# A transformer layer on eight cores: GpSimd pauses for VectorE's small splits, two weight pieces change engine, and four lists are put in another order

## The chip, the cores and the metric

The kernel runs as one program on all 8 cores of one Trainium2 chip. The metric is the device time in microseconds (us) of the slowest core. The time before is the median of three runs; one further execution was recorded by the hardware profiler, and every row shown here is of that one, of its slowest core (core 6) unless a line names another.

## What is computed

```python
x = x + _layernorm(attention(_layernorm(x), Wq, Wk, Wv, Wo))   # 2 x 512 x 512, 32 heads, 8 KV heads, causal, rotary
x = x + _layernorm(ffn(_layernorm(x), w_gate, w_up, w_down))
# attention: probs = softmax(q k^T / 4), out = probs v, then out @ Wo.T
# ffn: gate = x/128 @ w_gate.T; up = x/128 @ w_up.T; inter = silu(gate) * up        (512 -> 1376)
#      inter_q = int8(trunc(inter * 128)); down = inter_q @ w_down.T; int8(trunc(down * 128))
```

All inputs are float32. There is no gather and no traffic between cores: each core computes 128 rows of the output.

## The kernel before

Four cores share a sequence of 512 positions; each has 128 query rows and computes K and V for all 512. The order of the work is written out by hand, one instruction list for each engine, and the engines meet through semaphores.

**Front.** SyncE issues all loads on one queue: block 0 of x, the identity and the mask (`tab`), block 1 of x, wk, blocks 2 and 3 of x, the rotary tables, the core's own rows, wq, wv, the four chunks of the gate and up weights (`gu_raw`, with Wo behind the second) and, when the projections have read the space, the down weights (`wd_raw`, line 314). VectorE takes the statistics of each block of x and centres it (lines 524 to 528), TensorE transposes it and projects K, Q and V.

**Maxima.** Scores are computed twice. A first pass (`max_products`, line 831, and `max_mask`, line 839) gives scores of which VectorE takes the row maxima: six reductions for each of four pairs of KV heads (line 596), then the *split of the maxima* of that pair, a cast of 8 columns (line 604) and a subtraction (line 605), which turn them into a high and a low part. `max_split` counts these splits. TensorE transposes the parts (line 929), ScalarE copies them into `qT` (line 444), and the second pass (`score_products`, line 861, `score_mask`, line 867) gives scores with the maximum taken off, of which ScalarE takes the exponent (line 450). `ATTENTION` (lines 86 to 94) is TensorE's order and `SCALAR` (lines 102 to 108) ScalarE's: ("S", j, i) and ("E", j, i) are the score and the exponent of unit i of pair j, ("SM", ...) a score beside a maximum unit, ("T", j) the transposes of the maxima, ("V", half, kb) the product with V (line 878), ("O", half) the copy of that product (line 455) and its transposes (line 734), ("OT", half) the transposes of the normalised output (line 888), ("W", half, cols) a quarter of the Wo product (line 900). For each half VectorE divides by the sums (`rden`, line 633; `o_nat`, line 637) and copies the transposed output (`oT`, line 623; ScalarE has one of the four copies, line 435).

**Weights.** Each float32 weight is used as a high part (a cast to the matmul's format) and a low part (raw less high). The gate and up weights lie in 16 pieces `gu<chunk><k>`, of 768 columns in chunks 0 and 1, 704 in chunk 2 and 512 in chunk 3; the down weights in `wd0` to `wd3`, the first three of 1536 columns and the last of 1024. ScalarE makes the high parts of all gu pieces (`high`, line 386), five of them between exponents (`BETWEEN`, line 101). GpSimd makes the low parts of the first eight, each in three instructions of 256 columns (line 355), as soon as the high part is there. VectorE makes the low parts of the last eight (`low`, line 613) and both parts of the down weights (`split_wd`, lines 617 and 613). The high parts of the last eight lie over `probs0`, so they wait until the first half's product with V has read it.

**Norm and FFN.** The statistics of the Wo product (line 646), ScalarE's square root (line 363), the normalised sum `x2n` (line 660), its transposes and its high part `x2h` (line 466) lead into the gate and up products (line 972), chunk by chunk, with the rounding on VectorE between them, the transposes of the rounded values (line 981) and the down product (line 988). `keep_warm` (line 782) issues matmuls on zeros whose result nobody reads: two before the second half of the Wo product (`WARM_WO`), ten behind it.

## Time and profile before

| | |
|---|---|
| median of three runs | 94.67 us (94.64 to 94.86) |
| the profiled execution, its own time | 94.91 us |
| its span, core 6 | 92.9 us |
| spans of the eight cores | 91.1 to 92.9 us |
| busy: TensorE matmul, VectorE, ScalarE, GpSimd | 78.1 us (84%), 70.6 us (76%), 49.6 us (53%), 28.1 us (30%) |
| chain of waits that ended last: TensorE, ScalarE, VectorE, DMA | 60%, 18%, 7%, 6% |

The span runs from the first to the last instruction; 2.0 us of the execution's own time lie around it. Shares of busy time are averages over stages with different limits. What a stage is worth is read from the chain of waits and from the time lines of the engines in that stage. The granted clock of TensorE is full until TensorE has finished its work.

### The profile page before, as it was taken

The page shows a single profiled execution, that of the slowest core. Times are in us where ns is not written, and L with a number is a line of the kernel's source. Part 1 is how long each engine was busy: PE and PEld are TensorE (multiplying, and loading weights), DVE is VectorE, ACT ScalarE, POOL GpSimd, SP SyncE. Part 2 cuts the span into 40 slices and gives each one's busy share as a digit, 9 for nine tenths or more (in the row PEclk, how much of TensorE's full clock was granted, in tenths as well). Part 3 has the DMA queues.
Part 4 walks back from the last instruction along what each step waited for, and adds up shares of the span by engine and source line. Part 5 has one row for each costly group of instructions (what it writes and reads, how often), then busy time and mean ns, then how long its engine had stood idle before and what let it go on. Part 6 is the DMA issues. An engine that isn't in the chain of part 4 may idle for free.

```text
span 92.9 us, 1483 instructions; the slowest of 8 cores (91.1 to 92.9 us)
## 1 busy us (share of the span) xinstructions
PE 78.1 (84%) x530; PEld 59.5 (64%) x531; DVE 70.6 (76%) x167; ACT 49.6 (53%) x92; POOL 28.1 (30%) x45
## 2 busy tenths in 40 slices
PE   4994999999996999999979879969999999985000
PEld 1351998898794576733654376629999999974000
DVE  4616989978669999880999965889999998435930
ACT  5013545439999699967798275935512321443100
POOL 7950089300499999442900000000000000000000
PEclk9999999999999999999999999999999999999655
DMA  0989999999899999971000000000000000000030
GB/s 6 249 170 308 341 340 302 339 349 318 319 369 340 324 362 343 372 279 49 0 0 0 0 0 7 0 0 0 0 0 0 0 7 0 0 0 0 0 116 0
DMA packets 2599, 13.02 MB, mean 140 GB/s; under 512 B 288, under 2 KB 800, under 8 KB 1696
## 3 DMA queue, kind: packets, MB, share of 16 engines
q1 hardware_dynamic: 2448, 12.80, 42.4%
q10 hardware_dynamic: 144, 0.13, 0.4%
q8 instruction: 4, 0.07, 0.3%
q14 instruction: 3, 0.02, 0.1%
HBM read 12.66 MB, written 0.26 MB: 139 GB/s over the span
## 4 chain that ended last, share of the span: by engine, by line
PE 60%; ACT 18%; DVE 7%; DMA 6%; issue 2%; SPq 1%; DVEq 0%; ACTq 0%
PE ps L972 16%; PE ps L739 10%; DMA x<-x 6%; PE ps L988 6%; PE ps L861 6%; PE ps L878 6%; ACT guh L386 4%; PE ps L734 3%; ACT guh_late L386 3%; PE ps L831 3%; ACT qT L400 2%; PE ps L766 2%; ACT probs L450 2%; PE ps L900 2%; PE ps L867 2%
## 5 line engine op out<-in xcount | busy, mean ns | idle before, releaser
L355 POOL TENSOR_TENSOR gul<-gu_raw,guh 128x256 fp32r<-128x256 f32 x24 | 17.4, 768 | 11.6 <-ACT guh L386 11.6
L596 DVE TENSOR_REDUCE mx<-ps 128x1 f32<-128x512 f32 (+3 forms) x24 | 13.3, 593 | 2.3 <-PE ps L839 2.0
L450 ACT ACTIVATE probs<-ps 128x384 f32<-128x384 f32 (+1 forms) x24 | 11.7, 531 | 2.7 <-PE ps L867 2.6
L861 PE MATMUL ps<-qT,kT 128*128 128x256 f32 (+2 forms) x32 | 10.9, 393 | 0.1
L782 PE MATMUL ps<-warm 128*128 128x512 bf16 x31 | 8.9, 439 | 1.4 <-POOL warm L322 1.3
L831 PE MATMUL ps<-kT,qT 128*128 128x512 f32 (+2 forms) x24 | 9.0, 396 | 0.3 <-ACT qT L400 0.2
L861 PEld LDWEIGHTS ps<-qT,kT 128*128 128x128 f32 x32 | 5.4, 190 | 3.5 <-ACT probs L450 2.3
L972 PE MATMUL ps<-gul,x2h 128*128 128x384 f32 (+2 forms) x32 | 7.6, 319 | 0.0
L613 DVE TENSOR_TENSOR wdl<-wd_raw,wdh 128x1536 fp32r<-128x1536 f32 (+1 forms) x4 | 6.9, 1728 | 0.1
L782 PEld LDWEIGHTS ps<-warm 128*128 128x128 bf16 x32 | 3.4, 110 | 5.5 <-issue 2.1
L386 ACT ACTIVATE guh<-gu_raw 128x768 fp32r<-128x768 f32 x8 | 6.6, 842 | 0.0
L878 PE MATMUL ps<-probs,vone 128*32 128x512 f32 (+3 forms) x64 | 5.8, 445 | 0.6 <-ACT probs L450 0.6
L988 PE MATMUL ps<-wdh,qT 128*128 128x256 f32 (+1 forms) x22 | 5.7, 295 | 0.5 <-ACT qT L474 0.5
L483 ACT ACTIVATE f_y<-ps,gate_scale 128x384 f32<-128x384 f32 (+2 forms) x4 | 2.2, 548 | 7.1 <-PE ps L972 7.1
L613 DVE TENSOR_TENSOR gul<-gu_raw,guh_late 128x704 fp32r<-128x704 f32 (+1 forms) x8 | 5.9, 782 | 0.0
L867 PE MATMUL ps<-identb,maskb 128*128 128x128 bf16 (+1 forms) x24 | 5.9, 248 | 0.0
L617 DVE CAST wdh<-wd_raw 128x1536 fp32r<-128x1536 f32 (+1 forms) x4 | 4.1, 1030 | 2.4 <-DMA wd_raw<-wd 2.4
L839 PE MATMUL ps<-maskb,identb 128*128 128x128 bf16 (+1 forms) x24 | 5.8, 242 | 0.0
L972 PEld LDWEIGHTS ps<-gul,x2h 128*128 128x128 f32 x32 | 5.5, 189 | 0.0
L988 PE MATMUL ps<-wdl,qT 128*128 128x256 f32 (+1 forms) x22 | 5.4, 282 | 0.0
L343 POOL MEMSET kT<- 4x2048 f32 (+1 forms) x2 | 3.6, 1797 | 5.9 <-DVE x L528 5.8
L363 ACT ACTIVATE sd<-mv,epsc 128x1 f32<-128x1 f32 x8 | 2.3, 290 | 5.7 <-DVE mv L516 5.7
(108 smaller groups left out, 180.8 us busy)
## 6 DMA issues: line engine op xcount, KB each, us to landing
gu_raw<-gu SPq DMA_DIRECT2D x2, 1536.0 KB, 16.4
wd_raw<-wd SPq DMA_DIRECT2D x1, 2816.0 KB, 16.7
gu_raw<-gu SPq DMA_DIRECT2D x1, 1408.0 KB, 24.6
x<-x SPq DMA_DIRECT2D x4, 256.0 KB, 6.1
wq<-wq SPq DMA_DIRECT2D x1, 1024.0 KB, 9.5
wo_raw<-wo SPq DMA_DIRECT2D x1, 1024.0 KB, 21.0
gu_raw<-gu SPq DMA_DIRECT2D x1, 1024.0 KB, 27.5
wk<-wk SPq DMA_DIRECT2D x1, 256.0 KB, 6.2
```

The costliest lines, as they stand in the source:

```text
L355: ins = pool.tensor_tensor(lo[:, cols], raw[:, cols], hi[:, cols], ALU.subtract)
L386: act.activation(hi, raw, ACT.Copy).then_inc(w_hi[name], 1)
L450: act.activation(probs[half][:, 2 * pair + e, o:end], ps[:, S_BANK[n % len(S_BANK)], 0:end - o], ACT.Exp, scale=float(SCALE)).then_inc(exp ...
L596: dve.tensor_reduce(mx[j][:, qb, heads[0]:heads[-1] + 1], bank(max_bank(u))[:, 0:(qb + 1) * P * len(heads)].rearrange("p (e n) -> p e n", ...
L613: dve.tensor_tensor(lo, raw, hi, ALU.subtract).then_inc(w_lo[name], 1)
L739: ins = pe.matmul(where, lhs(k), w[:, k, cols], start=(k == 0), stop=(k == KD - 1))
L782: pe.matmul(bank(WARM_BANK), warm[:, 0:P], warm[:, :], start=True, stop=True)
L831: pe.matmul(blocks(max_bank(u), n * len(heads)).rearrange("p (e k) q -> p e k q", k=n), qT[:, j, qb * P:(qb + 1) * P], kT[:, j, heads[0]:h ...
L861: pe.matmul(dst, kT[:, j, e, kb * P:(kb + 1) * P], src, start=(kb < TB - 1), stop=False, skip_group_check=True)
L878: ins = pe.matmul(ps[2 * HD * i:2 * HD * (i + 1), PV_BANK, kb * P:S], vone[:, kb, g, :], probs_of(half, kb)[:, i, :], start=(kb == 0), sto ...
L972: ins = pe.matmul(ps[:, GU_BANK[c % 2][which], 0:CHUNKS[c]], a[:, k, :], gu_at(w, c, k, which), start=(i == 0), stop=(i == len(PRODUCTS) - 1))
L988: ins = pe.matmul(ps[:, DN_BANK[half], 0:D // 2], qT2[0:m, i, :], w[0:m, i, WIDE[half]], start=(i == 0 and w is wdh), stop=(i == NBLK - 1 ...
```

## The change

- GpSimd waits, before every second of its eight pieces, for a split of the maxima: for the first before gu01, the second before gu03, the third before gu11, the fourth before gu13.
- VectorE makes both parts of gu20 and gu21, before wd0; their high parts have a place of their own (`guh_mid`), so they wait for nothing but the load. ScalarE no longer makes them. The high part of gu13 comes one exponent earlier.
- VectorE splits wd3 where it made the low parts of gu20 and gu21, no longer in the FFN. The low part of gu23 moves from between the two statistics of the Wo product to behind the second norm's scale.
- ScalarE makes the high parts of gu32 and gu33 behind the second norm instead of before the first.
- TensorE: the last product with V goes ahead of the first output transposes, the second output transposes ahead of the second quarter of the Wo product, and the two warm matmuls there are gone.
- SyncE: block 1 of x is issued ahead of the identity and the mask.
- One copy of the identity and of the mask instead of two, read twice where two were read; GpSimd makes two casts fewer.

```diff
-WARM_LOAD, WARM_WO, WARM_NORM = (17, 3, 0, 0), 2, 10
+WARM_LOAD, WARM_NORM = (17, 3, 0, 0), 10
...
-ATTENTION += [("V", 1, 1), ("V", 1, 2), ("OT", 0), ("V", 1, 3), ("O", 1), ("W", 0, 0), ("W", 0, 1)]
+ATTENTION += [("V", 1, 1), ("V", 1, 2), ("V", 1, 3), ("OT", 0), ("O", 1), ("W", 0, 0), ("OT", 1), ("W", 0, 1)]
...
-LATE_ALONG = 2
+GU_MID = GU_LATE[0:2]
...
-BETWEEN = {(0, 1): "gu11", (1, 1): "gu12", (2, 1): "gu13", (3, 0): "gu20", (3, 1): "gu21"}
+BETWEEN = {(0, 1): "gu11", (1, 1): "gu12", (2, 0): "gu13"}
...
+        guh_mid, _ = place("guh_mid", [P, 2 * 2 * CHUNKS[EARLY]], F32R)
...
             sp.dma_start(x[:, 0, :], x_in[0]).then_inc(x_loaded[0], 16)
+            sp.dma_start(x[:, 1, :], x_in[1]).then_inc(x_loaded[1], 16)
             sp.dma_start(tab[:, T_EYE:T_END], tables[:, T_EYE:T_END]).then_inc(eye_loaded, 16)
-            sp.dma_start(x[:, 1, :], x_in[1]).then_inc(x_loaded[1], 16)
...
-            for name in GU_EARLY:
+            for n, name in enumerate(GU_EARLY):
+                if n % 2:
+
+                    pool.wait_ge(max_split, (n + 1) // 2)
...
-            for name in GU_LATE[LATE_ALONG:KD]:
+            for name in GU_LATE[2:KD]:
                 high(name)
             copy_oT()
             act.preload_act_table(ACT.Sqrt)
-            for name in GU_LATE[KD:]:
+            for name in GU_LATE[KD:KD + 2]:
                 high(name)
             root(LN1)
...
             act.preload_act_table(ACT.Silu)
+            for name in GU_LATE[KD + 2:]:
+                high(name)
...
+            for name in GU_MID:
+                split(name)
             for half in range(2):
-                for name in (("wd0", "wd1"), ("gu20", "gu21"))[half]:
-                    (low if half else split_wd)(name)
+                for name in (("wd0", "wd1"), ("wd3",))[half]:
+                    split(name)
...
-                    if n == LN1 and i == 0:
-                        low("gu23")
...
-            for name in GU_LATE[KD:]:
+            for name in GU_LATE[KD - 1:]:
                 low(name)
...
-                if c < 2:
-                    split_wd(f"wd{2 + c}")
+                if c == 0:
+                    split("wd2")
...
-                pe.matmul(blocks(max_bank(u), TB)[:, qb:(qb + 1) * len(heads):qb + 1, :], identb[:, 0, :],
-                          maskb[:, 0:len(heads), :], start=False, stop=True, skip_group_check=True).then_inc(max_psum, 1)
+                pe.matmul(blocks(max_bank(u), TB)[:, qb:(qb + 1) * len(heads):qb + 1, :], identb[:, :],
+                          maskb[:, :].unsqueeze(1).broadcast_to([P, len(heads), P]), start=False, stop=True, skip_group_check=True).then_inc(max_psum, 1)
...
             pe.wait_ge(mt_copied, NPAIR)
-            o_transposes(1)
-            keep_warm(WARM_WO)
             for cols in range(2):
                 output(1, cols)
```

VectorE, from the centring of its own rows to the second half's `o_nat` (`wd_raw`, `wdh`, `wdl` are the raw, high and low down weights, `gu_raw`, `guh_late` or `guh_mid`, `gul` those of the gate and up weights). Before:

```order
L608 TENSOR_SCALAR own<-own,mv 128x512
L617 CAST wdh<-wd_raw 128x1536
L613 TENSOR_TENSOR wdl<-wd_raw,wdh 128x1536
L617 CAST wdh<-wd_raw 128x1536
L613 TENSOR_TENSOR wdl<-wd_raw,wdh 128x1536
L633 RECIPROCAL rden_106<-ps 128x16
L637 TENSOR_TENSOR o_nat_92<-ps,rden_106 128x4x64 x2
L613 TENSOR_TENSOR gul<-gu_raw,guh_late 128x704 x2
L623 COPY oT_67<-ps 64x4x2x32 x2
L633 RECIPROCAL rden_107<-ps 128x16
L637 TENSOR_TENSOR o_nat_93<-ps,rden_107 128x4x64 x2
```

The same stretch with the change (wd3 has 1024 columns):

```order
L615 TENSOR_SCALAR own<-own,mv 128x512
L624 CAST guh_mid<-gu_raw 128x704
L620 TENSOR_TENSOR gul<-gu_raw,guh_mid 128x704
L624 CAST guh_mid<-gu_raw 128x704
...
L642 RECIPROCAL rden_107<-ps 128x16
L646 TENSOR_TENSOR o_nat_93<-ps,rden_107 128x4x64 x2
L624 CAST wdh<-wd_raw 128x1024
L620 TENSOR_TENSOR wdl<-wd_raw,wdh 128x1024
L630 COPY oT_68<-ps 64x4x2x32 x2
L642 RECIPROCAL rden_108<-ps 128x16
L646 TENSOR_TENSOR o_nat_94<-ps,rden_108 128x4x64 x2
```

Four instructions on gu20 and gu21 now stand ahead of wd0, and the two on wd3 stand where two on gu20 and gu21 stood.

TensorE, from the last products with V to the warm matmuls. Before:

```order
L878 MATMUL ps<-probs_69,vone 32x256 x4
L888 MATMUL ps<-tab,o_nat_92 128x128 x4
L878 MATMUL ps<-probs_69,vone 32x128 x4
L734 MATMUL ps<-tab,pv_sb_91 128x128 x4
L900 MATMUL ps<-wo_raw,oT_67 128x256 x4
L888 MATMUL ps<-tab,o_nat_93 128x128 x4
L782 MATMUL ps<-warm 128x512 x2
L900 MATMUL ps<-wo_raw,oT_68 128x256 x4
```

With the change:

```order
L886 MATMUL ps<-probs_70,vone 32x256 x4
L886 MATMUL ps<-probs_70,vone 32x128 x4
L896 MATMUL ps<-tab,o_nat_93 128x128 x4
L741 MATMUL ps<-tab,pv_sb_92 128x128 x4
L908 MATMUL ps<-wo_raw,oT_68 128x256 x2
L896 MATMUL ps<-tab,o_nat_94 128x128 x4
L908 MATMUL ps<-wo_raw,oT_68 128x256 x2
L908 MATMUL ps<-wo_raw,oT_69 128x256 x4
```

The last product with V no longer stands behind the transposes that need `o_nat` of the first half, and half of the first Wo product stands behind the second output transposes, where the warm matmuls were.

## Rows read from the trace of the kernel before

**Rows 1.** Chain of waits, in order of time: start us, us, what.
```profile
30.88 0.60 ACT qT L444
...
47.72 0.67 ACT guh_late L386
...
53.17 0.60 ACT pv_sb L455
...
58.43 2.19 ACT guh_late L386 x4
```

**Rows 2.** Time line of VectorE, splits of the maxima: start, duration, line, operation.
```profile
28.19 0.68 DVE L604 CAST ms<-mx 128x8 fp32r<-128x8 f32 x1
...
32.82 0.19 DVE L604 CAST ms<-mx 128x8 fp32r<-128x8 f32 x1
...
41.07 0.17 DVE L604 CAST ms<-mx 128x8 fp32r<-128x8 f32 x1
...
41.36 0.48 DVE L608 TENSOR_SCALAR own<-own,mv 128x512 f32<-128x512 f32 x1
```

**Rows 3.** Time line of GpSimd, the low parts of the first eight pieces.
```profile
24.58 12.54 POOL L355 TENSOR_TENSOR gul<-gu_raw,guh 128x256 fp32r<-128x256 f32 x18 [7.28 <-ACT guh L386]
...
43.52 2.82 POOL L355 TENSOR_TENSOR gul<-gu_raw,guh 128x256 fp32r<-128x256 f32 x3 [2.98 <-ACT guh L386]
```

**Rows 4.** Time line of VectorE, 44 to 62 us.
```profile
44.21 1.54 DVE L617 CAST wdh<-wd_raw 128x1536 fp32r<-128x1536 f32 x1 [2.37 <-DMA wd_raw<-wd]
...
47.88 0.95 DVE L617 CAST wdh<-wd_raw 128x1536 fp32r<-128x1536 f32 x1
...
50.53 0.25 DVE L633 RECIPROCAL rden<-ps 128x16 f32<-128x16 f32 x1
...
51.49 1.68 DVE L613 TENSOR_TENSOR gul<-gu_raw,guh_late 128x704 fp32r<-128x704 f32 x2
53.09 0.87 DVE L623 COPY oT<-ps 64x256 f32<-64x256 f32 x2
...
54.87 0.76 DVE L637 TENSOR_TENSOR o_nat<-ps,rden 128x256 f32<-128x256 f32 x2
...
59.53 0.42 DVE L646 BATCH_NORM_STATS2 stats<-ps 128x6 f32<-128x256 f32 x1
...
61.10 0.48 DVE L660 SCALAR_TENSOR_TENSOR x2n<-away,rstd,own 128x256 f32<-128x256 f32 x1
```

**Rows 5.** Time line of VectorE on core 1, where the down weights landed early.
```profile
42.65 0.96 DVE L617 CAST wdh<-wd_raw 128x1536 fp32r<-128x1536 f32 x1 [1.03 <-DMA wd_raw<-wd]
...
49.35 0.25 DVE L633 RECIPROCAL rden<-ps 128x16 f32<-128x16 f32 x1
```

**Rows 6.** Time line of VectorE, the split of wd3 in the FFN.
```profile
74.47 0.68 DVE L617 CAST wdh<-wd_raw 128x1024 fp32r<-128x1024 f32 x1
75.18 1.23 DVE L613 TENSOR_TENSOR wdl<-wd_raw,wdh 128x1024 fp32r<-128x1024 f32 x1
```

**Rows 7.** Time line of TensorE: score products, Wo product, the FFN's second transposes.
```profile
45.33 0.48 PE L861 MATMUL ps<-qT,kT 128*128 128x256 f32 x2
...
54.37 1.89 PE L900 MATMUL ps<-wo_raw,oT 128*128 128x256 f32 x8
56.10 0.60 PE L888 MATMUL ps<-tab,o_nat 128*128 128x128 f32 x4
...
57.22 1.99 PE L900 MATMUL ps<-wo_raw,oT 128*128 128x256 f32 x8
...
75.36 0.34 PE L981 MATMUL ps<-identb,q_int 128*128 128x128 bf16 x3
```

**Rows 8.** Time line of VectorE, statistics of blocks 1 and 2 of x.
```profile
7.61 0.69 DVE L524 BATCH_NORM_STATS2 stats<-x 128x6 f32<-128x512 f32 x1 [2.51 <-DMA x<-x]
...
8.96 0.69 DVE L524 BATCH_NORM_STATS2 stats<-x 128x6 f32<-128x512 f32 x1
```

**Rows 9.** The load of block 2 of x (issued at 2.58 us): time to landing.
```profile
DMA to landing us min/median/max: 6.3/6.3/6.3
```

More of the change, by code:

```diff
@@ L183, in layer_kernel @@
         warm, _ = place("warm", [P, D], BF16)
-        identb, _ = place("identb", [P, 2, P], BF16)
-        maskb, _ = place("maskb", [P, 2, P], BF16)
+        identb, _ = place("identb", [P, P], BF16)
+        maskb, _ = place("maskb", [P, P], BF16)
         epsc, _ = place("epsc", [P, 1], F32)
@@ L268, in weight @@
                 hi = guh[:, o:o + n] if i < EARLY else guh_late[:, o - first:o - first + n]
+                if name in GU_MID:
+                    hi = guh_mid[:, o - first:o - first + n]
                 return gu_raw[:, o:o + n], hi, gul[:, o:o + n]
@@ L332, in _ @@
             pool.wait_ge(eye_loaded, 16)
-            for i in range(2):
-                pool.tensor_copy(identb[:, i, :], identf).then_inc(masks_ready, 1)
-                pool.tensor_copy(maskb[:, i, :], tab[:, T_MASK:T_END]).then_inc(masks_ready, 1)
+            pool.tensor_copy(identb[:, :], identf).then_inc(masks_ready, 1)
+            pool.tensor_copy(maskb[:, :], tab[:, T_MASK:T_END]).then_inc(masks_ready, 1)
             pool.wait_ge(xn_ready, TB)
             pool.wait_ge(kt_zeroed, 1)
-            pool.wait_ge(masks_ready, 4)
+            pool.wait_ge(masks_ready, 2)
             for n, (rows, value) in enumerate(((slice(MROW, MROW + MROWS), 1.0), (slice(MROW, MROW + 2), 0.0))):
@@ L613, in low, with split @@
                 dve.tensor_tensor(lo, raw, hi, ALU.subtract).then_inc(w_lo[name], 1)
-            def split_wd(name):
+            def split(name):
                 dve.wait_ge(load_of(name), 16)
@@ L692, in _ @@
                                              op1=ALU.mult).then_inc(prod_done, 1)
-                split = []
+                cuts = []
                 for i, cols in enumerate(halves(n)):
                     dve.wait_ge(prod_done, 2 * c + i + 1)
-                    split.append(truncated(f, cols, f["y"][:, cols]))
-                rounded = [step(away_from_zero(f, cols, after)) for cols, after in zip(halves(n), split)]
+                    cuts.append(truncated(f, cols, f["y"][:, cols]))
+                rounded = [step(away_from_zero(f, cols, after)) for cols, after in zip(halves(n), cuts)]
                 for cols, after in zip(halves(n), rounded):
@@ L821, in max_waits @@
                     pe.wait_ge(kt_dve, 4)
-                    pe.wait_ge(masks_ready, 4)
+                    pe.wait_ge(masks_ready, 2)
                 if u >= len(MAX_BANK):
@@ L866, in score_mask @@
                 k, n = S_BANK[(j * SU + i) % len(S_BANK)], len(PARTS[i // 2])
-                pe.matmul(blocks(k, TB)[:, 0:2 * n - 1:2, :], maskb[:, 0, :], identb[:, 0:n, :], start=False, stop=True,
+                pe.matmul(blocks(k, TB)[:, 0:2 * n - 1:2, :], maskb[:, :],
+                          identb[:, :].unsqueeze(1).broadcast_to([P, n, P]), start=False, stop=True,
                           skip_group_check=True).then_inc(score_psum, 1)
@@ L980, in q_transposes @@
                 for i, (o, n, _) in enumerate([b for b in BLOCKS if b[2] == c]):
-                    ins = pe.matmul(ps[0:n, QT2_BANK[c % 2], i * P:(i + 1) * P], q_int[:, o:o + n], identb[:, 0, :],
+                    ins = pe.matmul(ps[0:n, QT2_BANK[c % 2], i * P:(i + 1) * P], q_int[:, o:o + n], identb[:, :],
                                     start=(i == 0), stop=True, skip_group_check=True)
```

## The prediction

> **What bounds the kernel now.** I read the spans of the cores first: they end close together, and from the maxima on their time lines have the same distances between instructions, so one core stands for all. Then the chain of waits. Up to 45 us it names mostly TensorE, but ScalarE sets the start of the score products: its copy of the first maxima starts at 30.88 directly behind the high part of gu10, and nothing ahead of that on ScalarE is touched by the change. Behind 45 us the chain names ScalarE twice where the change works: the high part of gu20 between two exponents (47.72, with gu21 behind it), and the copy of the second product with V at 53.17, which stood behind the first output transposes. At 58.43 come four high parts ahead of the square root [rows 1]. From 62.6 us to the last product TensorE runs without a gap worth naming. So a gain can only come from 45 to 62 us, and the time lines of VectorE and GpSimd tell whether it arrives.
>
> **What VectorE and GpSimd do to each other.** The two small instructions of a split take 0.17 us when GpSimd rests (the fourth split, 41.07) and 0.68 when it works (the first, 28.19) [rows 2]. GpSimd's 18 first instructions take 12.54 us, 0.69 each [rows 3]. So an instruction of VectorE that reads and writes SBUF waits until GpSimd's current one is through, and then has its turn. Large instructions pay as well: on core 1, where the down weights came early, VectorE needs 49.35 - 42.65 = 6.70 us for wd0 and wd1 while GpSimd makes its last three pieces; undisturbed, one piece takes 50.53 - 47.88 = 2.65 [rows 4, 5], two take 5.30. Three meetings cost 1.40, 0.47 each.
>
> **The change, part by part.**
>
> *GpSimd.* gu00 runs from 24.58 to 26.7. Then it waits for the first split, which starts at 28.19 [rows 2] and, alone, is done by 28.6. Six instructions of 0.69 [rows 3] bring it to 32.8; the second split starts at 32.82 [rows 2] and finds it resting: done by 33.2. Six more end at 37.4. The third split, due half a microsecond before, meets the last of them and is done at 37.7, about 0.3 us later than now; TensorE's order leaves the transposes behind it that much, so nothing is lost. Six more end at 41.9. The fourth split starts at 41.07 and now meets gu12: it ends at 42.0 and not at 41.4. TensorE needs it only behind the scores of the next pair, but VectorE's own queue moves: the centring of its rows (0.48) [rows 2] ends at 42.3. The first split, 1 us earlier, gains nothing, since ScalarE's copy waits for ScalarE [rows 1]. Behind the waits on GpSimd stand only its own pieces; TensorE wants them in the FFN, 18 us behind the last.
>
> *VectorE up to the first `o_nat`.* It had been idle for 2.37 us until the down weights landed at 44.2 [rows 4]. That gap takes gu20 and gu21. No row shows a cast of 704 columns. Its bounds are the 512 columns of the centring, 0.48 [rows 2], and the 1024 columns of wd3, 0.68 [rows 6]; the line through 1024 and 1536 columns (0.68, 0.95) [rows 4, 6] gives 0.51, and I take that. A low part of 704 columns takes (53.09 - 51.49) / 2 = 0.80 [rows 4]. With a step of 0.03 between cast and low part this is 2 x 1.34 = 2.68 us. gu13 now falls into it on GpSimd (it waits for the fourth split): three meetings, 1.40 [rows 5]. So gu20 and gu21 end at 42.3 + 4.1 = 46.4, later than the down weights land. wd0 and wd1 follow undisturbed, 5.30, to 51.7, where the first `rden` started at 50.53 [rows 4]: **1.2 us late**.
>
> *VectorE up to the second `o_nat`.* `rden` and `o_nat` take 51.49 - 50.53 = 0.96 [rows 4]; then wd3, 0.68 + 1.23 less 0.05 where they overlap = 1.86 [rows 6], in place of 1.60 for two low parts; the two copies of 0.87 less 0.1 of overlap [rows 4]; again `rden` and `o_nat`, 1.05 up to their end. Sum: 51.7 + 0.96 + 1.86 + 0.8 + 1.05 = 56.4, and it was 54.87 + 0.76 = 55.6 [rows 4].
>
> *ScalarE and TensorE.* Without gu20 and gu21 the exponents of the last pair come 0.7 us earlier, and with the last product with V ahead of the output transposes (0.59) the copy at 53.17 [rows 1] would come at 51.9, 1.24 us earlier. VectorE takes that away: the first output transposes wait for `o_nat` at 52.7, the first Wo product for VectorE's copies at 55.4. The second output transposes start at 56.45 instead of 56.10; behind them stand 0.46 of themselves and the second quarter, (56.10 - 54.37) / 2 = 0.87 [rows 7], which covers VectorE's and ScalarE's copies. The second half's product starts at 57.8 instead of 57.22 [rows 7]: **0.56 late**. The two warm matmuls that go were in a wait and cost nothing.
>
> *First norm.* The Wo product ended at 57.22 + 1.99 = 59.21 [rows 7], and its second statistic started only at 59.53 [rows 4], behind the low part of gu23, which is gone from there: 0.28 won. ScalarE's square root stood behind four high parts until 60.6 [rows 1], 0.2 past the variance; two of them are gone: 0.2 won. So `x2n`, 61.10 now [rows 4], comes **0.1 us late**.
>
> *FFN.* VectorE has one more low part (0.80) ahead of the first rounding, of which 0.29 is idle time now: 0.5 late there and at the second rounding. The rounded values of chunk 1 were ready where wd3's cast starts, 74.47 [rows 6], and TensorE uses them at 75.36 [rows 7]: 0.9 of cover, 0.4 is left; gone, it would cost what exceeds it. wd3's 1.86 are gone behind that. The high parts of gu32 and gu33, 0.55 each by the row of four [rows 1], lie behind a table load while ScalarE waits for the first products.
>
> *Front.* Block 1 of x was waited for until 7.61; but block 2 lands at 2.58 + 6.3 = 8.9, and its statistics started at 8.96 [rows 8, 9]. With the same bytes ahead of it, block 2 stays: the gain is 0.1 us at most, 0.08 taken. The identity comes later; block 0's transposes may be 2 us late before they meet block 2's. The casts that go stood in idle time. A repeated block costs TensorE nothing: one of the two score products of 256 columns already streams such an operand, and both take 0.48 [rows 7].
>
> *Sum.* 0.1 late in the norm, 0.08 early in front: zero. On the profiled execution, 92.9 us of span and 2.0 around it, that is 94.9; the median of the runs is 0.24 lower: **94.7 us**.
>
> **A rule beside the rows.** The rows put each meeting at 0.47 us on average [rows 4, 5]. The Trainium skill ("SBUF — State Buffer", "Who interferes with whom") calls the port pair that VectorE shares with GpSimd an exclusive lock: the one that issues second waits for the other's whole instruction. The rows agree that they take turns; by the whole instruction of 0.69 the sum would be the first rival's, by the rows it is the forecast's.
>
> **The rivals.**
>
> *The meetings cost more (slower).* If each of VectorE's instructions meets a whole one of GpSimd, 0.69 [rows 3] instead of 0.47, three meetings cost 2.07 and not 1.40. All of it lies on VectorE's queue from 42 to 56 us, so `rden` comes at 52.4 and the time is 95.4. For it: the small instructions pay up to 0.5 of 0.69 [rows 2]. Against: core 1's sum [rows 5]. It decides once the first `rden` starts later than 51.9. Chance 0.22; another 0.03 for the FFN's cover being too thin.
>
> *GpSimd is out of the way (faster).* If the fourth split and gu20, gu21 meet nothing, `rden` starts at 51.7 - 0.6 - 1.4 = 49.7; then VectorE's queue is 2.0 us earlier, TensorE's own order allows it (the copy of the second product with V at 51.9), and the time is 94.7 - 1.9 = 92.8. With half of that, 93.8. For it: it is what the idle 2.37 us [rows 4] promise. Against: GpSimd has 24 instructions of 0.69, and the pauses move the last ones to 42 to 44 us. Chance 0.27, most of it near the half, and 0.03 for a front that gives more than 0.28.
>
> *The pauses do not do what they say.* Two of four splits still meet GpSimd. That is in the forecast, and a split that meets nothing gives only what stands in the rival before.
>
> **How the numbers follow.** A measurement of this kernel can tell 0.3%, 0.28 us, from no change. Forecast, within that: 0.45. Faster 0.27 + 0.03 = 0.30, slower 0.22 + 0.03 = 0.25. The range reaches from half of the faster case, 93.8, to just under the slower one, 95.3; the cast's bounds (-0.06 to +0.34 on two) lie within.
>
> **What would show it.** Right: the first `rden` near 51.7, no idle time of VectorE from 42 to 56 us, GpSimd's last instruction past 44, the first split at 0.17 us, the second half's Wo product 0.4 to 0.7 us later against the fourth split than now, blocks 2 and 3 of x where they were. Wrong: VectorE idle ahead of the down weights or of the second `rden`, or a gap in TensorE behind 62 us.

## The result and the profile after

With the change the kernel takes 95.94 us (median of 4 executions, 95.59 to 96.21) against 94.66 for the kernel before on the same chip: a ratio of 1.0136, 95% interval 1.0098 to 1.0175. It is **slower**, by less than 2% but with the whole interval above 1; 94.7 was forecast, with a range from 93.8 to 95.3. On another chip the ratio was 0.9975 (r1_change_again, below), no difference that can be told. Why both hold is part of the answer.

The ratio leaves out executions in which one die (cores 0 to 3, or 4 to 7) ends over 1% behind the other; the effect found here can itself do that, so below the single executions are looked at too.

The page of the profiled execution (96.21 us); of its eight cores, number 3 ended last:

```profile
span 94.3 us, 1481 instructions; the slowest of 8 cores (90.9 to 94.3 us)
PE 81.3 (86%) x529; PEld 61.9 (66%) x529; DVE 71.6 (76%) x169; ACT 48.4 (51%) x90; POOL 27.9 (30%) x43
...
PEclk9999999999999999999999965589999999999996
...
PE 53%; DVE 24%; ACT 9%; DMA 7%; issue 2%; SPq 2%; DVEq 0%
```

Three things are new. The granted clock dips to half in the slices at 54 to 61 us; before it was full until TensorE had finished. VectorE has 24% of the chain, 7% before. And the cores no longer end together. Span and mean granted clock of each core:

```profile
core 0: 90.9 us, clock 0.981
...
core 3: 94.3 us, clock 0.954
...
core 5: 91.6 us, clock 0.963
...
core 7: 92.5 us, clock 0.963
```

**Where it goes slow.** TensorE's time line on core 3, with the wait ahead of an instruction and what ended it in brackets:

```profile
53.12 0.63 PE L896 MATMUL ps<-tab,o_nat 128*128 128x128 f32 x4 [1.31 <-DVE o_nat L646]
53.58 0.60 PE L741 MATMUL ps<-tab,pv_sb 128*128 128x128 f32 x4
55.67 2.07 PE L908 MATMUL ps<-wo_raw,oT 128*128 128x256 f32 x4 [1.49 <-DVE oT L630]
57.54 1.06 PE L896 MATMUL ps<-tab,o_nat 128*128 128x128 f32 x4
```

The same on core 0:

```profile
54.81 1.13 PE L908 MATMUL ps<-wo_raw,oT 128*128 128x256 f32 x4 [1.49 <-DVE oT L630]
55.99 0.63 PE L896 MATMUL ps<-tab,o_nat 128*128 128x128 f32 x4
56.45 2.76 PE L908 MATMUL ps<-wo_raw,oT 128*128 128x256 f32 x12
```

Core 3 waits 1.31 us for `o_nat` and 1.49 us for `oT`, core 0 1.36 and 1.49, with 1.1 us of work between. Then the same four products take 1.13 us on core 0 and 2.07 on core 3. The stretches of core 3 (busy share and instructions of PE, PEld, DVE, ACT, POOL, then the granted clock):

```profile
53.00:54.00 1.00, 0.89 (x8) 0.86 (x8) 0.97 (x2) 0.83 (x2) 0.00 (x0) 1.00 0.00 0
54.00:55.00 1.00, 0.18 (x2) 0.00 (x0) 1.00 (x2) 0.00 (x0) 0.00 (x0) 0.98 0.00 0
55.00:56.00 1.00, 0.33 (x1) 0.33 (x2) 0.90 (x4) 0.00 (x0) 0.00 (x0) 0.50 0.00 0
...
60.00:61.00 1.00, 1.00 (x4) 0.72 (x4) 0.00 (x0) 0.99 (x3) 0.00 (x0) 0.50 0.06 16
61.00:62.00 1.00, 1.00 (x4) 0.81 (x3) 0.00 (x0) 0.47 (x1) 0.00 (x0) 0.60 0.00 0
```

0.50 is TensorE at 1.2 GHz. It falls within the second wait and stays down for 6.8 us, most of which TensorE works without a gap. Cores 5 and 7 fall as well, for 3.4 us; cores 0, 1, 2, 4 and 6 do not, though the distances between their rows up to there agree with core 3's to 0.06 us. The Trainium skill ("TensorE: Matmul & The Clock Gate", "The HAM clock gate") says that what sets the clock watches TensorE's activity freely and does not reset when a kernel starts. The trace fits that in that alike cores come out differently; it does not show what decides.

To compare cores I count from ScalarE's copy of the first maxima (30.88 before [rows 1]; 30.98 on core 3 now) to the first `x2n`, which closes the first norm. Before it is 61.10 - 30.88 = 30.22 us [rows 1, 4], and within 0.03 of that on all eight cores. Now it is 30.47 to 30.53 on the five cores at full clock, and 33.26, 31.69 and 31.83 on cores 3, 5 and 7. The fall costs core 3 2.8 us, and the kernel ends with its slowest core. Core 3's two instants, 64.24 - 30.98 = 33.26:

```profile
30.98 0.59 ACT L449 ACTIVATE qT<-ps 4x512 fp32r<-4x512 f32 x1
...
64.24 0.48 DVE L667 SCALAR_TENSOR_TENSOR x2n<-away,rstd,own 128x256 f32<-128x256 f32 x1
```

**VectorE and GpSimd.** VectorE's time line on core 3:

```profile
41.43 0.65 DVE L612 TENSOR_TENSOR ms<-mx,ms 128x8 f32<-128x8 f32 x1
...
42.40 1.05 DVE L624 CAST guh_mid<-gu_raw 128x704 fp32r<-128x704 f32 x1
43.49 1.30 DVE L620 TENSOR_TENSOR gul<-gu_raw,guh_mid 128x704 fp32r<-128x704 f32 x1
44.71 1.05 DVE L624 CAST guh_mid<-gu_raw 128x704 fp32r<-128x704 f32 x1
45.80 0.89 DVE L620 TENSOR_TENSOR gul<-gu_raw,guh_mid 128x704 fp32r<-128x704 f32 x1
...
51.93 0.25 DVE L642 RECIPROCAL rden<-ps 128x16 f32<-128x16 f32 x1
```

GpSimd's on the same core:

```profile
33.37 4.18 POOL L360 TENSOR_TENSOR gul<-gu_raw,guh 128x256 fp32r<-128x256 f32 x6 [0.44 <-DVE ms L612]
37.87 7.51 POOL L360 TENSOR_TENSOR gul<-gu_raw,guh 128x256 fp32r<-128x256 f32 x9 [0.31 <-DVE ms L612]
```

GpSimd takes its last nine instructions in one go, up to 45.4, and until then VectorE meets it: 0.65 for the second instruction of the fourth split, 1.30 for a low part that takes 0.89 alone, two casts of 1.05 (0.52 alone, in b4_all). The first `rden` stands 20.95 us behind the copy of the maxima, where it was 18.7 to 19.65.

**The end** became shorter, by 1.3 us as t1 below puts it, which nobody had asked for. Landing times of the two output transfers on core 6, each 128 KB:

```profile
out<-own SPq DMA_DIRECT2D x1, 128.0 KB, 1.8
out<-own ACTq DMA_DIRECT2D x1, 128.0 KB, 1.8
```

In the kernel before, on the same core, the second took longer:

```profile
out<-own ACTq DMA_DIRECT2D x1, 128.0 KB, 3.5
```

And the DMA queues of the kernel before, on that core, from 90 us to the end (packets, MB, share):

```profile
q10 hardware_dynamic: 112, 0.10, 10.3%
q14 instruction: 1, 0.01, 2.6%
```

Among the packets of ScalarE's queue (q10) one of instructions (q14, 8 KB) moves. It began at 90.35 and held its DMA engine for 1.19 us; with the change it begins at 88.60, ahead of every output packet.

### The profile page after: what moved, and what is told of

It is laid out like the page before. It is cut to its first block, busy times and chain, and to the rows that moved or that the text cites. A ratio compares the mean times of both kernels' runs of the same rounds, so it can differ in the third digit from the quotient of the medians.

```text
span 94.3 us, 1481 instructions; the slowest of 8 cores (90.9 to 94.3 us)
## 1 busy us (share of the span) xinstructions
PE 81.3 (86%) x529; PEld 61.9 (66%) x529; DVE 71.6 (76%) x169; ACT 48.4 (51%) x90; POOL 27.9 (30%) x43
## 4 chain that ended last, share of the span: by engine, by line
PE 53%; DVE 24%; ACT 9%; DMA 7%; issue 2%; SPq 2%; DVEq 0%
PE ps L978 16%; PE ps L746 9%; DMA x<-x 7%; PE ps L908 7%; PE ps L994 6%; DVE wdl L620 5%; ACT guh L391 4%; PE ps L868 3%; DVE wdh L624 3%; PE ps L838 2%; DVE gul L620 2%; ACT qT L405 2%; PE ps L741 2%; DVE guh_mid L624 2%; PE ps L773 2%
## 5 line engine op out<-in xcount | busy, mean ns | idle before, releaser
L360 POOL TENSOR_TENSOR gul<-gu_raw,guh 128x256 fp32r<-128x256 f32 x24 | 17.9, 779 | 10.1 <-ACT guh L391 9.2
L789 PE MATMUL ps<-warm 128*128 128x512 bf16 x30 | 9.8, 494 | 1.3 <-POOL warm L325 1.3
L908 PE MATMUL ps<-wo_raw,oT 128*128 128x256 f32 x16 | 6.5, 576 | 1.5 <-DVE oT L630 1.5
L908 PEld LDWEIGHTS ps<-wo_raw,oT 128*128 128x128 f32 x16 | 4.6, 304 | 2.7 <-DVE oT L630 1.7
L531 DVE BATCH_NORM_STATS2 stats<-x 128x6 f32<-128x512 f32 x4 | 2.7, 687 | 3.2 <-DMA x<-x 3.2
```

The source lines that it names most:

```text
L360: ins = pool.tensor_tensor(lo[:, cols], raw[:, cols], hi[:, cols], ALU.subtract)
L789: pe.matmul(bank(WARM_BANK), warm[:, 0:P], warm[:, :], start=True, stop=True)
L908: ins = pe.matmul(ps[:, WO_BANK[cols], 0:D // 2], oT[half][:, h, :], wo_raw[:, half, h, WIDE[cols]], start=(half == 0 and h == 0), stop=(h ...
```

## The experiments

Ratios are to the kernel before on the same chip. They ran on other chips, on which the kernel before takes 94.91 to 95.51 us and not 94.66, so a time that misses what was expected by a few tenths says little; the ratios and the instants decide. "x2n" and "rden" are counted as above. The warm matmuls that some runs add compute nothing that is used.

**Fill both waits.** `keep_warm(n)` issues n matmuls on the warm tile.

```
+                if half == 0:
+                    keep_warm(5)
                 pe.wait_ge(o_ready, 2 * (half + 1))
...
                 if cols == 0:
+                    if half == 0:
+                        keep_warm(6)
                     pe.wait_ge(ot_copied[half], 2)
```

> The changed kernel with 5 warm matmuls (on zeros, nobody reads them) in TensorE's wait ahead of the first output transposes and 6 ahead of the first Wo product; nothing else differs. Theory 1, the clock: TensorE's two waits of 1.3 and 1.5 us let its granted clock fall to half on some cores, and the slowest core is always one of these. Then no core falls below full before the down product has ended, the first x2n stands 30.5 us behind ScalarE's first copy of the maxima on all eight cores, and the time is 94.5 to 95.0 us. Theory 2, VectorE's queue alone makes the change slower and the clock is a by-product of one profile: 95.7 to 96.1 us, as the change.

93.56 us (93.45 to 93.64), ratio 0.9793 [0.9757, 0.9828]; x2n +30.48 to +30.50 on all eight cores, spans 91.1 to 91.7; the time is under the 94.5 to 95.0 expected. With eleven more matmuls (0.26 us of the second wait is left) and VectorE's instants up to x2n where they are in the change at full clock, the kernel is 2% faster than before. What made the change slow is the clock and not the waits' length.

**Only the two warm matmuls that the change dropped.** In the kernel before:

```
             o_transposes(1)
-            keep_warm(WARM_WO)
```

> The kernel before without its two warm matmuls ahead of the second half's Wo product. Theory 1: its waits in that stretch are short (0.65 and 0.8 us), so the clock stays full and the time is 94.6 to 94.9. Rival 3, the two warm matmuls that the change removed were what kept the clock: cores fall to half at about 57 us and the time is 95.5 or more.

95.62 us, ratio 1.0027 [1.0001, 1.0053]; x2n +30.21 to +30.26, so no core's clock fell in the profiled execution. The time is over the 94.6 to 94.9 expected and within the rival's 95.5 or more, but the kernel before takes 95.36 on this chip; the instants decide against the rival. Dropping the two is not enough to bring the fall about, and g1 below, which keeps them, has it.

**GpSimd's eighth piece later**, in the change:

```
-                    pool.wait_ge(max_split, (n + 1) // 2)
+                    pool.wait_ge(*((w_lo["wd3"], 1) if n == 7 else (max_split, (n + 1) // 2)))
```

> The changed kernel in which GpSimd waits with gu13 for the low part of wd3 instead of for the fourth split. Both theories on VectorE's queue: the three meetings of gu20 and gu21 go, the first rden stands 19.4 to 19.6 us behind ScalarE's first copy of the maxima (20.95 now) and x2n 29.0 to 29.3 (30.5 now on cores at full clock). Theory 1: TensorE's first wait almost goes and no core falls; 93.2 to 93.7 us. Theory 2: 1.4 less than the change, 94.5.

92.99 us (92.20 to 93.64), ratio 0.9706 [0.9637, 0.9775]. rden +19.47 on six cores, x2n +29.0: the meetings with this one piece cost 1.5 us of VectorE's queue, the forecast's 1.40. In two of four executions the slowest core has a mean clock of 0.963 or 0.967 and a span 1.3 to 1.4 us over the next; that no core would fall had been expected.

**wd3 split in the FFN again**, in the change:

```
-                for name in (("wd0", "wd1"), ("wd3",))[half]:
+                for name in (("wd0", "wd1"), ())[half]:
...
-                if c == 0:
-                    split("wd2")
+                if c < 2:
+                    split(f"wd{2 + c}")
```

> The changed kernel with wd3 split where the kernel before split it, in the FFN behind chunk 1. The first rden stays at 20.95, the second comes 1.0 to 1.2 us earlier (limited by TensorE's own transposes), x2n at 29.3 to 29.5. TensorE's wait ahead of the Wo product goes, the one of 1.3 us ahead of the first output transposes stays. Theory 1: if it needs both waits, no core falls and the time is 93.5 to 94.0; if the first is enough, some cores still fall and the time is 94.5 to 95.5. Theory 2: 94.8.

93.76 us (92.82 to 93.96), ratio 0.9795 [0.9735, 0.9855]. x2n +29.53 on six cores, 0.95 earlier than in the change; +31.01 and +30.98 on cores 2 and 4, whose clock fell. Their waits were 1.32 and 0.53 us. The second had been expected to go altogether, so the run does not show that the first alone is enough; and with a fall 94.5 to 95.5 us had been expected.

**No pauses**, in the change:

```
-                if n % 2:
-                    pool.wait_ge(max_split, (n + 1) // 2)
```

> The change without the two kinds of pauses of GpSimd: it subtracts its eight early pieces of gate and up without waiting for the maxima to be split. Theory (the granted clock falls on some cores in the thin stretch behind the first norm, and VectorE's queue sets how late that stretch begins): the first split of the maxima meets GpSimd (0.55 to 0.7 us in place of 0.17), which nobody waits for; the fourth no longer meets it (0.19 in place of 0.65), so that the first norm's row sum stands at 20.3 to 20.4 us behind ScalarE's first copy of the maxima on all cores, where the change had 20.95; the first row of the sum for the second norm on cores at full clock at +29.9 to +30.1 (change: +30.48). TensorE still stands 1.3 and 1.5 us at the two transposes' waits, so the clock may still fall to 0.50 on one to three cores: 94.5 to 95.5 us with that, 93.0 to 93.6 without. Rival (the pauses do what they are made for and the rest of VectorE's queue is free of GpSimd because of them): without them the splits in the scores take 0.5 us longer each and the first norm comes later than +20.95.

93.89 us, ratio 0.9885 [0.9842, 0.9929]; rden +20.28 to +20.31 as expected, x2n +29.81 to +29.85 on the five cores at full clock (at least +29.9 expected). The pauses cost 0.66 us. The clock fell on three cores (+31.13 to +31.29), by 1.3 to 1.5 us and not up to 2.8, which fits the time being below the 94.5 expected.

**Only the pauses**, in the kernel before:

```
-            for name in GU_EARLY:
+            for n, name in enumerate(GU_EARLY):
+                if n % 2:
+                    pool.wait_ge(max_split, (n + 1) // 2)
```

> The kernel before with the change's pauses of GpSimd and nothing else of it. Theory (pauses only move GpSimd's pieces later, onto the fourth split of the maxima and the pieces behind it): splits 1 and 2 of the maxima 0.17 each, the fourth 0.65 in place of 0.19, one or two of the pieces that VectorE takes next 0.4 us longer; the first norm's row sum at +20.1 to +20.6 us (before +19.65), the first row of the sum for the second norm at +30.3 to +30.7 (before +30.22), output transfers 2.7 to 3.5 us; ratio 1.001 to 1.006, and up to 1.02 if the clock falls on a core. Rival (the pauses are worth time by themselves): ratio 0.985 to 0.997.

95.38 us, ratio 0.9998 [0.9964, 1.0032]. The fourth split took 0.22 and 0.65 as expected, but VectorE then still idled for the down weights (2.5 us on core 3, 3.4 on core 6), which took most of the loss up: rden +19.6 to +20.2 (+20.1 to +20.6 expected), x2n +30.21 to +30.52. The ratio is under the 1.001 to 1.006 expected, and not the rival's either: the pauses won and cost nothing that can be told there. In the change they cost 0.66 us (b1), where the two middle pieces fill that idle time.

**Only block 1 of x ahead of the table**, in the kernel before:

```
             sp.dma_start(x[:, 0, :], x_in[0]).then_inc(x_loaded[0], 16)
+            sp.dma_start(x[:, 1, :], x_in[1]).then_inc(x_loaded[1], 16)
             sp.dma_start(tab[:, T_EYE:T_END], tables[:, T_EYE:T_END]).then_inc(eye_loaded, 16)
-            sp.dma_start(x[:, 1, :], x_in[1]).then_inc(x_loaded[1], 16)
```

> The kernel before, with block 1 of x issued ahead of the table as in the change, and nothing else of it. Theory (the front gives 0.1 to 0.3 us, all else stays): the first copy of the maxima 0.1 to 0.3 us earlier in the mean of the cores, the first row of the sum for the second norm +30.2 us behind it on all cores, no core's granted clock below 0.97 on average, the output transfers on ScalarE's queue still 2.7 to 3.5 us to land; ratio to before 0.997 to 1.000. Rival (the shorter end of the change comes from where x stands in the queue): the output transfers land in 1.8 to 2.1 us and the ratio is 0.985 to 0.988.

94.43 us, ratio 0.9958 [0.9936, 0.9981], 0.4 us where the prediction had 0.08 and this run's theory at most 0.3; the output transfers take 2.8 to 3.5 us as before.

**Two more instructions on VectorE**, of 0.06 us each, in the kernel before:

```
+            for i in range(2):
+                dve.memset(junk[:, i:i + 1], 0.0)
```

> The kernel before with two memsets of one column of a tile of its own on VectorE, behind the centring of the table, where VectorE waits for nothing that depends on them; about 0.13 us of work. Theory (the 8 KB packet in which an engine fetches its next instructions falls among the output transfers, and VectorE's count of instructions ahead of the end sets where): the fetch moves ahead of the output transfers, these land in 1.8 to 2.1 us where they took 2.7 to 3.5, and the time falls by 1.0 to 1.4 us (ratio 0.985 to 0.99). Rival (the fetch belongs to another engine, or the landing time has another cause): the transfers still take 2.7 to 3.5 us, ratio 0.999 to 1.002.

93.63 us, ratio 0.9879 [0.9843, 0.9915]. Two memsets of one column make the kernel 1.2% faster. All instants up to the last are the old ones (x2n +30.22); the transfers on ScalarE's queue land in 1.8 to 2.0 us. On core 6, the stretch from 88 to 89 us, ahead of the output packets:

```profile
DMA packets 1, 0.01 MB, mean 8 GB/s; under 512 B 0, under 2 KB 0, under 8 KB 0
...
q14 instruction: 1, 0.01, 2.1%
```

**Two more on ScalarE**, in the kernel before:

```
+            for i in range(2):
+                act.activation(junk[:, i:i + 1], epsc[:, :], ACT.Copy)
```

> The kernel before with two copies of one column on ScalarE early in the program, about 0.4 us of its work where it is on no chain. Theory (the late 8 KB packet of instructions is VectorE's: two more instructions on VectorE moved it ahead of the output transfers and gave 1.28 us): nothing moves, the output transfers on ScalarE's queue take 2.7 to 3.5 us, ratio 0.998 to 1.003. Rival (any two instructions on any engine shift it, or it is ScalarE's own): 1.8 to 2.1 us to land, ratio 0.985 to 0.99.

95.56 us, ratio 1.0013 [0.9985, 1.0040], landing in 2.8 to 3.9 us. So two more instructions do it on VectorE and not on ScalarE. VectorE's count sorts every profile of this study without an exception: with 167 instructions of VectorE (before, a2, b2, b3, t2) the transfer on ScalarE's queue lands in 2.7 to 3.9 us on each core, with 169 (the other eleven kernels, the change among them) in 1.8 to 2.2. No other count was run.

**Fill one wait of the two**, in the change: the first pair of lines of a1 alone (w1), or its second alone (w2).

> The change with five matmuls of the warm tile ahead of the first two transposes behind the first norm, so that TensorE's first wait there (1.3 us) is filled and the second (1.5 us) is not. Theory (either wait can let the granted clock fall, as the first alone did on two cores with the Wd piece back; both together do it most surely): times between those with both filled (93.6) and the change (95.9): 93.4 to 95.6; on zero to three cores the first row of the sum for the second norm is later than +30.48 us, by 0.5 to 2.8 us, the first wait of those cores at full clock in any case. Rival (the first wait is what starts the fall): no core later than +30.5, 93.4 to 93.8 us.

> The change with six matmuls of the warm tile ahead of the first multiplication with Wo, so that TensorE's second wait (1.5 us) is filled and the first (1.3 us) is not. Theory: the first wait alone lets the clock fall on zero to two cores, and what follows is filled, so that it comes back sooner: the first row of the sum for the second norm at +30.5 on most cores and at most +31.8 on the others; 93.4 to 94.9 us. Rival (the second wait is what matters): no core later than +30.5, 93.4 to 93.8 us.

93.45 us, ratio 0.9801 [0.9767, 0.9835], and 93.48, 0.9806 [0.9772, 0.9840]. No core falls in either; the waits left are 1.55 in the one, 1.31 and 0.19 in the other. The numbers of both rivals came, and as explanations they exclude each other: neither wait does it alone. My theory, that one such wait is enough, was wrong. One row of w1, core 0:

```profile
55.27 1.13 PE L910 MATMUL ps<-wo_raw,oT 128*128 128x256 f32 x4 [1.55 <-DVE oT L630]
```

The two waits do it together. Whether it matters that they are two, or only that they sum to more, these runs do not separate: w1 and w2 also wait less in sum (1.55 and 1.50) than the change (2.80).

**GpSimd's piece later and wd3 back, together**, in the change; the piece waits for `w_lo["wd1"]`, VectorE's last low part ahead of the first norm:

> The change with the two edits of the first runs together: GpSimd takes its eighth piece only when VectorE has split the weight piece ahead of the first norm (so the fourth split of the maxima and the two middle pieces of gate and up are not met), and the third piece of Wd is split in the feed-forward part again. Theory: the first norm's row sum at +19.5 us, the second's 1.9 us earlier than in the change, less for what GpSimd's late piece meets; the first row of the sum for the second norm at +28.0 to +28.8 on cores whose clock does not fall; 91.8 to 92.8 us. If the clock falls on a core behind the first norm as it did with the piece of Wd back: +1.4 us on that core, 93.3 to 94.0. Rival (the late piece of GpSimd meets VectorE's work behind the first norm and gives back what was won): second row sum no earlier than with the Wd piece back alone (+23.7), time 93.0 to 93.8 with no fall of the clock.

90.85 us (90.77 to 90.98), ratio 0.9584 [0.9556, 0.9612]: the best kernel of the study. rden +19.46 to +19.72, x2n +28.18 to +28.29 on all cores. TensorE on core 3:

```profile
51.46 0.66 PE L896 MATMUL ps<-tab,o_nat 128*128 128x128 f32 x4
52.34 0.63 PE L741 MATMUL ps<-tab,pv_sb 128*128 128x128 f32 x4 [0.22 <-ACT pv_sb L460]
53.09 1.13 PE L908 MATMUL ps<-wo_raw,oT 128*128 128x256 f32 x4
54.26 0.63 PE L896 MATMUL ps<-tab,o_nat 128*128 128x128 f32 x4
```

No wait in this stretch is over 0.25 us on any core and no clock falls; nothing had to be filled. What of this TensorE's new order gives is not shown: the same lists of VectorE and GpSimd with the old order were not run. The time is under the expected 91.8; that I had started from the 95.4 us of the kernel before on the chip of the first runs, 0.45 more than here, is about half of that. Added up, 2.04 earlier at x2n, 1.3 at the end and 0.4 in front are 3.7 of the 3.95 us.

**The change again, and a wait put into the kernel before**, on a further chip. The second casts wd1 three times, to the same values:

```
+                for _ in range(2 * (name == "wd1")):
+                    link(dve.tensor_copy(weight(name)[1], weight(name)[0]))
                 dve.tensor_copy(weight(name)[1], weight(name)[0]).then_inc(w_hi[name], 1)
```

and the third has, besides:

```
                 pe.wait_ge(exp_done, NPAIR * SU)
+                if half == 0:
+                    keep_warm(6)
                 pe.wait_ge(o_ready, 2 * (half + 1))
```

> The change as it is, on the chip of the next two. Theory: as on the first chip, ratio 1.009 to 1.018, one to three cores of the profiled execution with the first row of the sum for the second norm 1.2 to 2.8 us later than +30.48 and a mean granted clock under 0.968. Rival (the fall belonged to the first chip): ratio 0.978 to 0.985, no core later than +30.53.

> The kernel before, in which VectorE casts the weight piece wd1 three times in place of once, the same values, so that the first norm's row sum comes 1.9 us later (+20.6 to +21.6) and TensorE waits 0.7 to 1.6 us ahead of the first output transposes, with its wait of 0.8 us for the copy of the second product with V close behind. None of the change's edits is in it. Theory (waits close together let the clock fall on some cores): the first row of the sum for the second norm at +30.9 to +32.0 on cores at full clock, 1.2 to 2.8 us later on one to three others, in at least half of the executions one core's mean clock under 0.968. With 169 instructions of VectorE the output transfers land in 1.8 to 2.2 us (1.3 us won). Ratio 1.012 to 1.03 with the fall, 1.000 to 1.006 without. Rival (something else in the change makes the clock fall): no core falls.

> The kernel of the run before with six matmuls of the warm tile ahead of the first output transposes. Theory: same instants on cores at full clock within 0.2 us, no core falls, ratio 1.000 to 1.006. Rival (the fall comes from elsewhere): cores fall as without them.

The change: 95.69 us (94.48 to 96.35, 11 executions), the kernel before 95.51. The ratio of the executions compared is 0.9975 [0.9932, 1.0019], so my 1.009 to 1.018 missed. The clock came as expected: in the profiled execution core 5 alone has x2n at +31.65 and 0.962. In each of the eleven some core's mean clock is 0.963 or less. How many cores fall and how far decides between 94.5 and 96.4 us, and the kernel before is 0.85 us slower on this chip than on the first. That cores fall is thus shown on both chips. Whether the change loses to the kernel before is not: it does by 1.4% on the first, and on this one no difference can be told.

The two others: 97.56 us, ratio 1.0214 [1.0169, 1.0259], and 95.73, 1.0030 [1.0010, 1.0051]. Core 0 of the first:

```profile
54.78 0.63 PE L890 MATMUL ps<-tab,o_nat 128*128 128x128 f32 x4 [2.95 <-DVE o_nat L639]
55.34 0.43 PE L880 MATMUL ps<-probs,vone 128*32 128x128 f32 x8
56.57 1.09 PE L736 MATMUL ps<-tab,pv_sb 128*128 128x128 f32 x4 [0.81 <-ACT pv_sb L455]
57.45 3.06 PE L902 MATMUL ps<-wo_raw,oT 128*128 128x256 f32 x8
```

The last of these took 1.89 before [rows 7]. Five cores fall (x2n +33.48 to +34.79, the last on core 0, whose first `rden` is also 1.1 us later than on any other), three do not (+31.96 to +32.24); with the first wait filled all eight stand at +31.80 to +32.24. The first wait is 1.55 to 1.84 us on seven cores and 2.95 on core 0, longer than the 0.7 to 1.6 expected, and more cores fall than the one to three expected. None of the change's edits is in these kernels: waits close together are enough, and filling the first gives 1.8 us back. Two cores fall with 1.56 us, the length that w1 has without a fall; here 0.81 stands behind it. Core 0's stretches say the same of a longer wait:

```profile
53.00:54.00 1.00, 0.00 (x0) 0.00 (x0) 0.96 (x3) 0.00 (x0) 0.00 (x0) 1.00 0.00 0
...
55.00:56.00 1.00, 0.76 (x12) 0.32 (x10) 1.00 (x2) 0.17 (x1) 0.00 (x0) 1.00 0.00 0
56.00:57.00 1.00, 0.43 (x2) 0.46 (x3) 0.97 (x3) 1.00 (x2) 0.00 (x0) 0.70 0.00 0
57.00:58.00 1.00, 1.00 (x6) 0.91 (x5) 0.29 (x3) 0.78 (x2) 0.00 (x0) 0.50 0.07 16
```

The clock is full through the wait of 2.95 us and through the work behind it, and falls in the second wait (55.76 to 56.57). A long wait with none near it was not run beyond 1.55 us.

Put side by side (waits in us on a core at full clock; "low" counts executions in which a core's mean clock is 0.967 or less, in kernels with the short end, where 0.969 is the lowest otherwise):

| kernel | TensorE's waits | low | x2n, full clock | ratio |
|---|---|---|---|---|
| change, first chip | 1.31 + 1.49 | 4 of 4 | +30.48 | 1.0136 |
| change, further chip | 1.31 + 1.49 | 11 of 11 | +30.49 | 0.9975 |
| b1, no pauses | 0.66 + 1.49 | 4 of 4 | +29.82 | 0.9885 |
| a4, wd3 back | 1.32 + 0.53 | 3 of 4 | +29.53 | 0.9795 |
| a3, gu13 later | 0.22 + 0.96 | 2 of 4 | +29.0 | 0.9706 |
| w1 | 1.55 | 0 of 4 | +30.49 | 0.9801 |
| w2 | 1.31 + 0.19 | 0 of 4 | +30.49 | 0.9806 |
| a1, both filled | 0.26 | 0 of 4 | +30.49 | 0.9793 |
| b4 | 0.22 | 0 of 4 | +28.2 | 0.9584 |
| g1, wait in before | 1.55 to 1.84 + 0.81 | 4 of 4 | +31.96 to +32.24 | 1.0214 |
| g2, that wait filled | 0.81 (0.35 ahead of it on two cores) | 0 of 8 | +31.80 to +32.24 | 1.0030 |

a3 is the odd row: six of its cores wait less in sum than w1's. Cores 2 and 6 of it wait 0.36 + 1.47 and 0.20 + 1.10, and its falls lie in executions without a trace, so which waits stood ahead of them stays open.

## Why the prediction was wrong

**The step that failed** is that of ScalarE and TensorE. It had the right waits in it, and VectorE's instants behind them within 0.2 us: the first output transposes wait for `o_nat`, the first Wo product for `oT`. It priced them by their starts, added what is late (0.56) and went on with every later duration as in the trace of before. "The two warm matmuls that go were in a wait and cost nothing" holds for the kernel before to 0.3% (a2). But I did not ask what TensorE's clock does where waits of 1.3 and 1.5 us now frame 1.1 us of work. Behind it, products of 1.13 us take 2.07. The term that was put at nothing, the clock behind these waits, cost up to 2.8 us on one core, and the slowest of eight counts. None of the rivals had it: the slower one is about VectorE, and what it stood for did not come.

**Right: VectorE's queue.** The first `rden` was put at 20.8 us behind the copy of the maxima (51.7 - 30.88 [rows 1]) and is at +20.95; the slower rival's point was 51.9, +21.0. Three meetings of 0.47 were forecast for the two middle pieces; there were three, at 0.53, 0.41 and 0.53, and the small one at 0.48. The pauses and the cast of 704 columns (0.52, forecast 0.51) came out as worked out. A whole instruction of 0.69 is paid at none of these meetings, 0.41 to 0.53 is. The Trainium skill ("SBUF — State Buffer", "Who interferes with whom") says that whoever issues first has the shared port pair for its whole instruction and that the other blocks; a VectorE instruction that comes while one of GpSimd's runs would wait for the rest of it, so these rows do not contradict the page, only the slower rival's reading of it.

**Nearly right: the first norm.** 0.1 us late was forecast, and 0.26 is measured at full clock. The end of the last Wo product is 0.79 later against the copy of the maxima, where I had 0.56 (core 0: 56.45 + 2.76 - 30.09 = 29.12; before 28.33 [rows 1, 7]), and 0.53 came back from the statistic and the square root, where I had 0.48.

**Right: the FFN at nothing.** From `x2n` to the last rounding it takes 23.45 us before, and the same in the change.

**Too small: the front.** 0.08 was taken; b3 says 0.4 us [0.2, 0.6]. The prediction held block 2 fixed ("with the same bytes ahead of it, block 2 stays"), from core 6 alone. The traces show otherwise. Block 2's statistics in the change, core 6:

```profile
8.44 0.69 DVE L531 BATCH_NORM_STATS2 stats<-x 128x6 f32<-128x512 f32 x1 [2.18 <-DMA x<-x]
```

Before they started at 8.96 [rows 8]. In the mean of eight cores it is 8.39 in the change and 8.35 in b3, against 8.71 before; over all traces, 8.40 in the ten with block 1 ahead and 8.83 in the seven without, and ScalarE's copy of the first maxima is 0.36 earlier too. Why the block starts earlier with the same bytes ahead of it was not taken apart.

**Missing: the end.** 1.3 us came from VectorE's count of instructions, 169 in place of 167. In the change it is a gain by accident. Without it the change would, by an estimate from these numbers (1.3 of 94.66 us), have been about 2.7% slower on the first chip.

**The sum as it should have been:** -1.3 (end) - 0.4 (front) + 0.26 (norm) = -1.4 us, a ratio of 0.985, at full clock. Measured are 0.979 to 0.981 (a1, w1, w2), with intervals of 0.004 to either side. So 0.4 to 0.5 us more was gained than the terms explain, and what gives it stays open. Then the clock: from 0.980 to 1.0136 on the first chip, 3.2 us, where the trace has 94.3 - 91.3 = 3.0 between core 3 and the cores that did not fall.

**The rival "GpSimd is out of the way"** did not come with the change, but in part with a3 and b4: the first `rden` is at +19.5 there, where the rival had 49.7 - 30.88 = +18.8. It takes another place for gu13 than the pause gives it.

## What to carry to other kernels

When an edit opens a wait of TensorE, price it twice: by its length, and, if a second wait stands near, by what the work behind it takes at half the clock. Then look at every core and several executions, since the slowest one counts. Before keeping such an order, ask what would make the late engine early: here one piece of GpSimd's and one of VectorE's moved to where nobody waits, and the kernel that had lost 1.4% won 4.2% (1.8% of it from the end and the front).

A gain or loss of a per cent that sits behind the last computation may have nothing to do with the edit: compare the landing time of the last transfer, and the instruction packets beside it, before crediting anybody.

## What the runs showed of the hardware

The granted clock fell to 0.50 in the midst of a busy kernel, on one to five of eight cores, in the change on cores whose rows up to there were alike. It stayed for 3 to 7 us, mostly of work without gaps, and cost a core 1.2 to 2.8 us. A single wait of 1.55 us did not do it in 4 executions; two of 0.66 and 1.49 us, with 1.1 us of work between, did in each of 4.

An engine's instructions come by DMA while it works, and that can be paid for. The Trainium skill ("Runtime: NRT & Kernel Launch", "Instruction fetch mechanics") calls the cost of crossing into the next block mostly hidden. The packets here are of 8 and 16 KB, and the rows show a cost for the last one alone: 8 KB among the output packets lengthened a landing of 1.8 to 2.2 us to 2.7 to 3.9, and 0.12 us of memsets in idle time on VectorE moved it out of the way for 1.2% of the time. It took 0.3 to 1.2 us on its DMA engine; how it holds up the others that long was not taken apart.
